# A masked depthwise 3x3 convolution on one core: other work for four engines in the last batch

**Profiler page.** The page is one execution under the profiler, slowest core; times in us unless marked ns, Lnnn a source line. Parts: engine busy times, 40 slices in busy tenths (PEclk is TensorE's granted clock), DMA queues, the critical chain, the costliest instruction groups (busy, mean ns, idle before and its releaser), DMA issues.

```text
span 1331.8 us, 8367 instructions
## 1 busy us (share of the span) xinstructions
PE 1074.7 (81%) x2720; PEld 490.5 (37%) x2720; DVE 953.7 (72%) x782; ACT 793.5 (60%) x791; POOL 19.2 (1%) x44
## 2 busy tenths in 40 slices
PE   0003988877989998887898997887788899999998
PEld 0002533433433543333333543333333354444443
DVE  0000767767788787776778886776778888999998
ACT  6877678634567777723666767753466753444443
POOL 0000000000000000000000000000000000000000
PEclk9999999999999899999999999999999999999999
DMA  8999799999999999999999999999999989998555
GB/s 356 422 417 422 299 424 423 425 424 421 417 421 399 375 422 424 418 425 424 404 424 414 375 382 422 424 423 424 424 417 415 386 328 385 387 397 327 210 203 218
DMA packets 100431, 517.64 MB, mean 389 GB/s; under 512 B 11842, under 2 KB 12738, under 8 KB 61988
## 3 DMA queue, kind: packets, MB, share of 16 engines
q1 hardware_dynamic: 45092, 315.76, 58.3%
q10 hardware_dynamic: 55296, 201.35, 37.1%
HBM read 315.74 MB, written 201.33 MB: 388 GB/s over the span
## 4 chain that ended last, share of the span: by engine, by line
DMA 58%; PE 16%; DVE 12%; ACT 9%; issue 2%; SPq 2%; ACTq 1%
DMA out_dram<-outs 52%; PE conv_ps L391 15%; DVE outs L507 9%; DMA slots<-x_dram 6%; ACT outs L353 5%; ACT slots L321 3%; DVE outs L521 3%; SPq L255 2%; ACT outs L352 1%; PE taps_ps L391 1%; ACTq L326 1%; PE hid_ps L391 0%; ACTq L329 0%; ACT L321 0%; ACT h_sb L335 0%
## 5 line engine op out<-in xcount | busy, mean ns | idle before, releaser
L391 PE MATMUL conv_ps<-slots,mats 128*128 128x510 f32 (+3 forms) x2328 | 1018.0, 594 | 120.0 <-DVE outs L521 119.7
L507 DVE SCALAR_TENSOR_TENSOR outs<-slots,taps,outs 128x1020 f32<-128x1020 f32 (+1 forms) x576 | 738.2, 1282 | 236.8 <-ACT outs L353 222.9
L391 PEld LDWEIGHTS conv_ps<-slots,mats 128*128 128x128 f32 x2328 | 442.1, 193 | 686.1 <-issue 680.4
L353 ACT ACTIVATE outs<-slots,bias_sb,taps 128x2040 f32<-128x2040 f32 x192 | 398.1, 2074 | 0.1
L321 ACT ACTIVATE slots<-slots 128x2048 f32<-128x2048 f32 x192 | 364.6, 1899 | 23.7 <-DMA slots<-x_dram 23.6
L352 ACT ACTIVATE outs<-bias_sb 128x8 f32<-128x8 f32 x192 | 41.4, 215 | 489.2 <-DMA out_dram<-outs 398.0
L521 DVE TENSOR_TENSOR outs<-outs,conv_ps 128x1024 f32<-128x1024 f32 x192 | 233.2, 1215 | 15.6 <-PE conv_ps L391 14.4
L391 PE MATMUL conv_ps<-w_sb 128*48 128x144 f32 x144 | 25.6, 340 | 117.1 <-ACT slots L321 116.9
L504 DVE TENSOR_REDUCE group_sums<-sums 128x3 f32<-128x48 f32 x4 | 0.8, 197 | 107.1 <-ACT slots L321 107.1
L391 PEld LDWEIGHTS conv_ps<-w_sb 128*48 128x48 f32 x144 | 20.1, 148 | 120.9 <-issue 116.9
L306 POOL TENSOR_SCALAR_AFFINE_SELECT mats<-taps 128x128 f32<-128x128 f32 x36 | 18.5, 536 | 1223.2 <-PE conv_ps L391 720.4
(11 more groups left out here) (21 smaller groups left out, 8.7 us busy)
## 6 DMA issues: line engine op xcount, KB each, us to landing
slots<-x_dram SPq DMA_DIRECT2D x300, 1024.0 KB, 9.8
out_dram<-outs ACTq DMA_DIRECT2D x384, 512.0 KB, 8.9
halo<-x_dram SPq DMA_DIRECT2D x12, 64.0 KB, 10.5
w_sb<-w_dram SPq DMA_DIRECT2D x2, 144.0 KB
w_sb<-w_dram SPq DMA_DIRECT2D x1, 72.0 KB
w_sb<-b_dram SPq DMA_DIRECT2D x2, 3.0 KB
bn<-gamma_dram SPq DMA_DIRECT2D x2, 0.2 KB
bn<-beta_dram SPq DMA_DIRECT2D x2, 0.2 KB
```

What stands on the lines that cost most here:

```text
L353: act.activation(rows(o, 0, ROWS, 1, W), rows(xt(n), 0, ROWS, 0, W - 1), ACT.Identity, scale=tap(n, 3), bias=bias_sb[:, g:g + 1]).then_inc ...
L391: return nc.tensor.matmul(out_ap, lhsT, rhs, start=start, stop=stop)
L507: return V.scalar_tensor_tensor(o, xr, tap(n, k), o, ALU.mult, ALU.add)
```

**Old kernel.**

| | us |
|---|---|
| median of 3 runs | 1331.41 (1328.7 to 1337.85) |
| the profiled execution | 1333.71 |
| its span | 1331.8 |
| PE busy | 1074.7 (81%) |
| DVE busy | 953.7 (72%) |
| ACT busy | 793.5 (60%) |
| GpSimd busy | 19.2 (1%) |
| DMA, mean over the span | 389 GB/s |

**Computes.**

```python
pooled = x.mean(axis=(2, 3))
t = pooled @ w1.T
t = relu(gamma * (t - running_mean) * rsqrt(running_var + 1e-5) + beta)
wt = (t @ w2.T + b2).reshape(b * 192, 1, 3, 3) * MASK   # MASK: row 0 whole, row 1 only its left tap
out = conv(x.reshape(1, b * 192, 256, 256), wt, padding=1, groups=b * 192) + bias
```

**Patch.** In the last batch, from its fifth tile on (tiles 148 to 191 of 0 to 191), a tile is made in another way:

- ACT writes the products of tap 1 for rows 4 to 7 into PSUM, and bias and left tap of all rows into a buffer z of its own.
- PE computes taps 1 and 0 (no longer 2) for rows 0 to 3.
- DVE adds tap 0 of rows 4 to 7 in PSUM, adds the last row of z to PSUM, copies the last column to the output buffer, and writes tap 2 of all rows plus PSUM to the output buffer in one instruction (two where the row above lies apart).
- GpSimd adds rows 0 to 6 of z to the output buffer. One DMA of a whole tile then stores it.

Slots 0 to 5 hold no input any more once their tiles are done: three become z buffers, three more output buffers. The 24 loads of this batch use the other 18 slots and are issued later, seven tiles' time for every five of them. The PSUM tensors are declared anew as two of 2048 elements.

```diff
--- before.py
+++ after.py
@@ -45,6 +45,17 @@
 BUSY = TPB - LEAD
 MIXED = 8
 BANK = 512
+LAST = 4
+ZS = 3
+XO = 3
+DEAD = ZS + XO
+GR = 7
+FIRST_L = NT - TPB + LAST
+LIVE = S - DEAD
 HI = 64
 KH = GPB * TAPS // 2
 PARTS = ((0, TAPS), (TAPS, KH), (KH, GPB * TAPS))
@@ -57,6 +68,16 @@
 def order(pb, kind, m):
     return pb * TPB + (m if kind == "pass" else OTHERS + m)
+def late_turn(j):
+    return NT - TPB + DEAD + (j - LEAD) * 7 // 5
+def place(b, i):
+    return S - LIVE + (i - S) % LIVE if b == B - 1 and i >= S else i % S
 def steps():
@@ -80,7 +101,7 @@
                 at[b * TPB + BUSY + k].append(nxt[k])
         else:
             for j in range(LEAD, OTHERS):
-                at[b * TPB + j - LEAD].append(("again", b, j))
+                at[late_turn(j)].append(("again", b, j))
     return before, at
@@ -92,7 +113,7 @@
 def slot_of(load):
     kind, b, m = load
-    return ring(m) if kind == "pass" else m if kind == "keep" else (KEEP + m) % S
+    return ring(m) if kind == "pass" else m if kind == "keep" else place(b, KEEP + m)
 def counts():
@@ -155,13 +176,15 @@
         h_sb = sb("h_sb", [HI + HID + 1, 1])
         GAMMA, BETA, MEAN, VAR, ROOT, RSTD, VAR_EPS, SHIFT = (bn[:, i:i + 1] for i in range(8))
-        conv_ps = [ctx.enter_context(nc.psum_tensor(f"conv_ps{i}", [P, AF], F32)) for i in range(2)]
-        hid_ps = ctx.enter_context(nc.psum_tensor("hid_ps", [P, BANK], F32))
-        taps_ps = [ctx.enter_context(nc.psum_tensor(f"taps_ps{i}", [P, BANK], F32)) for i in range(3)]
+        tile_ps = [ctx.enter_context(nc.psum_tensor(f"tile_ps{i}", [P, FREE], F32)) for i in range(2)]
+        conv_ps = [ps[:, 0:AF] for ps in tile_ps]
+        hid_ps = tile_ps[0][:, AF:AF + BANK]
+        taps_ps = [tile_ps[0][:, AF + BANK:], tile_ps[1][:, AF:AF + BANK], tile_ps[1][:, AF + BANK:]]
         landed = [sem(f"landed{i}") for i in range(S)]
-        stored = [sem(f"stored{i}") for i in range(OUT)]
+        stored = [sem(f"stored{i}") for i in range(OUT + XO)]
         const_in = sem("const_in")
         halo_in = sem("halo_in")
         cleared = sem("cleared")
@@ -182,6 +205,10 @@
         b_tap0 = sem("b_tap0")
         b_done = sem("b_done")
         done = sem("done")
+        seed_tap0 = sem("seed_tap0")
+        low_added = sem("low_added")
+        z_made = sem("z_made")
+        z_added = sem("z_added")
         def slot(s):
             return slots[:, s * FREE:(s + 1) * FREE]
@@ -190,13 +217,27 @@
             return x_g[b * GPB + i // TPG][:, (i % TPG) * FREE:(i % TPG + 1) * FREE]
         def xt(n):
-            return slot(n % TPB % S)
+            return slot(place(n // TPB, n % TPB))
         def rows(t, lo, hi, c0=0, c1=W):
             return t.rearrange("p (r w) -> p r w", w=W)[:, lo:hi, c0:c1]
+        def out_place(n):
+            if n < FIRST_L:
+                return n % OUT
+            k = (n - FIRST_L) % (OUT + XO)
+            return (FIRST_L + k) % OUT if k < OUT else k
         def out_buf(n):
-            return outs[:, n % OUT * FREE:(n % OUT + 1) * FREE]
+            k = out_place(n)
+            return outs[:, k * FREE:(k + 1) * FREE] if k < OUT else slot(ZS + k - OUT)
+        def stores_of(k, n):
+            return sum(32 if m < FIRST_L else 16 for m in range(n) if out_place(m) == k)
+        def z_buf(n):
+            return slot((n - FIRST_L) % ZS)
         def tap(n, k):
             b, g = n // TPB, n % TPB // TPG
@@ -210,7 +251,8 @@
             if n % TPG == 0:
                 return halo[:, :]
-            return xt(n - 1)[:, (ROWS - 1) * W:] if n % TPB % S == 0 else None
+            follows = place(n // TPB, n % TPB) == place(n // TPB, n % TPB - 1) + 1
+            return None if follows else xt(n - 1)[:, (ROWS - 1) * W:]
         block = ctx.enter_context(nc.Block())
@@ -219,8 +261,9 @@
             def freed(m):
-                sp.wait_ge(done, m + 1)
-                if m % TPG < TPG - 1:
+                below = m % TPG < TPG - 1
+                sp.wait_ge(done, m + 2 if below and m + 1 >= FIRST_L else m + 1)
+                if below:
                     sp.wait_ge(edge_done, m + 2)
             def load(what):
@@ -250,6 +293,9 @@
                     i = KEEP + m
                     if m < PASS and b < B - 1:
                         sp.wait_ge(pooled, order(b + 1, "pass", OTHERS - PASS + m) + 1)
+                    elif b == B - 1 and i >= S:
+                        freed(late_turn(m))
                     else:
                         freed(b * TPB + i - S)
                 sp.dma_start(slot(s), x_dram(b, i)).then_inc(landed[s], 16)
@@ -257,6 +303,8 @@
             def load_halo(g):
                 if g:
                     sp.wait_ge(edge_done, (g - 1) * TPG + 1)
+                    if (g - 1) * TPG >= FIRST_L:
+                        sp.wait_ge(done, (g - 1) * TPG + 1)
                 else:
                     sp.wait_ge(cleared, 2)
                 sp.dma_start(halo[1:P:2, :], x_rows[g][0, P - 1]).then_inc(halo_in, 16)
@@ -280,8 +328,8 @@
                     load(what)
                 if n % TPG == 4 and n // TPG + 1 < B * GPB:
                     load_halo(n // TPG + 1)
-            for k in range(OUT):
-                sp.wait_ge(stored[k], 32 * len(range(k, NT, OUT)))
+            for k in range(OUT + XO):
+                sp.wait_ge(stored[k], stores_of(k, NT))
         CONSTS = 16 * 14
         TAPS_SET = 3
@@ -291,11 +339,11 @@
             gp.memset(bn[:, :], 1.0).then_inc(cleared, 1)
             gp.memset(sums[:, :, :], 0.0).then_inc(cleared, 1)
             gp.memset(h_sb[:, :], 1.0).then_inc(ones_set, 1)
-            for gg in range(B * GPB):
+            def matrices(gg, count):
                 b, g = gg // GPB, gg % GPB
                 gp.wait_ge(taps_set, TAPS_SET * b + (1 if g == 0 else TAPS_SET))
-                for j, k in enumerate(PE_TAPS):
+                for j, k in enumerate(PE_TAPS[:count]):
                     m = 3 * gg + j
                     if m >= MATS:
                         if j < 2:
@@ -306,6 +354,18 @@
                     gp.affine_select(out=mats[:, m % MATS, :], in_=w.to_broadcast([P, P]),
                                      compare_op=ALU.is_equal, fill=0.0, base=0, pattern=[[-1, P]],
                                      channel_multiplier=1).then_inc(mats_built, 1)
+            for gg in range(B * GPB - 2):
+                matrices(gg, 3)
+            matrices(B * GPB - 2, 2)
+            for n in range(FIRST_L, NT):
+                ob, zb = out_buf(n), z_buf(n)
+                gp.wait_ge(z_made, n - FIRST_L + 1)
+                gp.wait_ge(done, n + 1)
+                gp.tensor_tensor(ob[:, 0:GR * W], ob[:, 0:GR * W], zb[:, 0:GR * W], ALU.add).then_inc(z_added, 1)
+                if n == NT - 2 * TPG + 4:
+                    matrices(B * GPB - 1, 2)
         @block.scalar
         def _(act):
@@ -352,6 +412,30 @@
                 act.activation(rows(o, 0, ROWS, 0, 1), bias_sb[:, g:g + 1].to_broadcast([P, ROWS]), ACT.Copy)
                 act.activation(rows(o, 0, ROWS, 1, W), rows(xt(n), 0, ROWS, 0, W - 1), ACT.Identity, scale=tap(n, 3),
                                bias=bias_sb[:, g:g + 1]).then_inc(started, 1)
+            def start_last(n):
+                g = n % TPB // TPG
+                s, lands = conv_load(n)
+                act.wait_ge(landed[s], lands)
+                act.wait_ge(done, n - 1)
+                x_n, z = xt(n), z_buf(n)
+                act.activation(tile_ps[n % 2][:, AF:], x_n[:, AF - W:FREE - W], ACT.Copy, scale=tap(n, 1))\
+                   .then_inc(started, 1)
+                k = n - FIRST_L
+                if k < ZS:
+                    act.wait_ge(edge_done, NT - TPB + k + 2)
+                else:
+                    act.wait_ge(z_added, k - ZS + 1)
+                act.activation(rows(z, 0, ROWS, 0, 1), bias_sb[:, g:g + 1].to_broadcast([P, ROWS]), ACT.Copy)
+                act.activation(rows(z, 0, ROWS, 1, W), rows(x_n, 0, ROWS, 0, W - 1), ACT.Identity, scale=tap(n, 3),
+                               bias=bias_sb[:, g:g + 1]).then_inc(z_made, 1)
+            def store_last(n):
+                i = n % TPG
+                act.wait_ge(z_added, n - FIRST_L + 1)
+                act.dma_start(out_g[n // TPG][:, i * FREE:(i + 1) * FREE], out_buf(n))\
+                   .then_inc(stored[out_place(n)], 16)
             act.wait_ge(cleared, 3)
             first = BEFORE[:TPB]
@@ -370,6 +454,14 @@
             for n in range(NT):
                 b, i = n // TPB, n % TPB
                 last_of_batch = i == TPB - 1
+                if n + 1 >= FIRST_L:
+                    if n + 1 < NT:
+                        start_last(n + 1)
+                    if n < FIRST_L:
+                        store(n)
+                    elif n - 2 >= FIRST_L:
+                        store_last(n - 2)
+                    continue
                 if not last_of_batch:
                     start(n + 1)
                 if i == 1:
@@ -377,13 +469,15 @@
```

(46 more changed lines are left out.)

**Effect.** New time over old: 0.9708, so faster.

| | before | after |
|---|---|---|
| median, us | 1333.93 (6 runs) | 1293.9 (6 runs, 1292.49 to 1300.08) |
| ratio | | 0.9708, 95% interval 0.9677 to 0.9738 |
| span of the profiled execution | 1331.8 | 1298.3 |
| DVE's end of tile 147 to its end of tile 191 | 228.7 | 185.0 |
| from there to the end of the span | 3.1 | 8.5 |

The kernel became 40 us faster. The two last lines are read from the timelines: the end of DVE's last instruction of a tile is its start plus its duration. Before, that is 1098.74 + 1.22 to 1327.47 + 1.22; after, 1103.59 + 1.22 to 1287.50 + 2.33. The stage gained 43.7 us and the end gave 5.4 back, net 38.3.

What follows compares the result with a forecast made beforehand. The prediction took compute to bound the last batch, with DVE pacing the new tiles at 4.25 us and DMA limiting part, mean 4.4 us. 1331 - 30 for 43 tiles + 6 for the end = 1307 us, range 1295 to 1322.

Steps and rivals of the forecast that it cites:

- compute bounds the last batch: Last batch: compute, not DMA, sets the pace; from 1220 us on DMA stands at 0.53 while PE is always busy.
- DVE would set the new pace: Changed tiles: DVE needs 4.25 us a tile, more than PE, ACT or GpSimd.
- its add of one row: DVE's add of one row of 256 in a changed tile: about 0.45 us.
- GpSimd's add of at most 4.1 us: GpSimd's add of 1792 elements a changed tile: at most 4.1 us, scaled from a 128-element select of 294 ns.
- the longer end: After DVE's last instruction: a GpSimd add of 4 us and a whole-tile store follow, some 6 us more.
- PE's tile: Changed tiles: with a third of its matmuls gone, PE goes from about 5.14 to 3.4 us a tile.
- the allowance for DMA: Changed tiles during again-loads: 1.8 MB at 393 GB/s is 4.6 us, so the mean tile was taken as 4.4 us.
- the old stage: Last 44 tiles before the change: some 225 us from 1100 us on, entered in the sum at 5.1 us a tile.
- the one tile left out: Last batch: the sum of the gain counted 43 tiles, 43 x (5.1 - 4.4) = 30 us.
- The rival that did not come: Changed tiles: GpSimd and DVE block each other at SBUF, adds 5.6 us, about 1360 us; slower by over 1%: 0.07.

**Why the prediction was wrong.**

**The main cause.** Before the change the tiles of the last batch were held by PE and DVE almost equally: PE had 5.14 us of matmuls a tile and was busy in all but 1.3 us of the stage, and DVE had 5.06 us of work, or 4.96 with the overlap of its instructions. The change took both down, PE to 3.67 us and DVE to 4.16, and the 44 changed tiles went from 228.7 to 185.0 us. Both were needed. With PE's third product put back into the changed kernel it took 1337.47 us against 1333.03 before, nothing gained; with PE's third product alone left out of the old one, 1328.54 against 1333.03. The timing of the loads alone, in the old kernel, gave 1332.08 against 1332.49. The change also gives the tiles six output buffers instead of three; what they bring was not tried by themselves.

**What held.** That compute bounds the last batch; that DVE would set the new pace (forecast 4.25 us a tile, measured 4.16 in steady tiles and 185.0 / 44 = 4.20 on average; its add of one row, put at 0.45 where a quarter of the 1024-element add's 1214 ns would be 0.30, took 0.43); GpSimd's add of at most 4.1 us (measured 4.00); the longer end, forecast 6 us, measured 8.5 - 3.1 = 5.4. Of the add, the Trainium skill, GPSIMD Engine Reference, section 3.1, gives 4497 ns for 2048 elements; scaled to 1792 that is an estimate of 3.9 us. The trace agrees, at 4.00 us. PE's tile, forecast at 3.4 us, took 3.67, still below DVE's.

**The step that failed: the allowance for DMA.** The prediction took the 393 GB/s of the stretches with a DMA share of 1.0 for all that DMA can move, found 4.6 us a tile for the 1.8 MB of one store and five sevenths of a load, and so raised the mean pace from 4.25 to 4.4. But that was no ceiling. In those stretches the old kernel's engines asked for little more: one load and one store, 2.1 MB, in 5.14 us are 408 GB/s. With PE's third product left out, and so tiles of 4.96 us, the old kernel moved 415 GB/s; the changed kernel moved 427, at a share of 1.01, and 1.8 MB / 427 GB/s is 4.2 us, as long as DVE's tile was on average. From 1110 to 1290 us DVE waited for no store, so the allowance should have been nothing. The share of busy time does not tell a full DMA from a nearly full one; the GB/s of the 40 slices of the page before, with 422 to 425 in many of them, would have warned of it:

```profile
GB/s 356 422 417 422 299 424 423 425 424 421 417 421 399 375 422 424 418 425 424 404 424 414 375 382 422 424 423 424 424 417 415 386 328 385 387 397 327 210 203 218
```

That the prediction had compute and not DMA set the old pace is right for the stage as a whole, but what it said of DMA, a share of 0.53, is from after 1220 us, when the loads are over. While they ran, ACT of the old kernel waited 73.2 us for stores to leave one of the three output buffers and DVE waited 8.6 us for ACT, so that DVE's tiles between 1105 and 1219 us were 5.4 us apart; PE, which had run ahead, lost only 1.3 us by it. Why stores were late while DMA moved less than it can stays open.

The size of the stores was no reason: with each store cut in two halves the changed kernel took 1292.78 us at 422 GB/s. That DMA is close to being the limit is real: with the loads issued one a tile instead of five in seven tiles the kernel took 1301.87 us, and DVE waited for stores in ten tiles.

**The sizes.** Forecast: 43 x (5.1 - 4.4) = 30 us off the stage. Measured: 44 x (5.20 - 4.20) = 43.7. The 13.6 us between them are the DMA allowance, 44 x 0.15 = 6.6; the old stage, which took 228.7 / 44 = 5.20 a tile and not 5.1, 44 x 0.1 = 4.4; DVE's pace, 44 x 0.045 = 2; and the one tile left out, 0.7. The old tile of 5.20 is PE's 5.14 with the 1.3 us in which PE waited for DVE and about as much that the rows do not place. Each of these terms made the gain too small, the DMA allowance most: without it the prediction's own sum is 1331 - 43 x 0.85 + 6 = 1300. With the measured gain and end it is 1331 - 43.7 + 5.4 = 1293, and the median was 1293.9, just under the range that began at 1295. The six runs of the old kernel beside it have a median of 1333.93 us, 2.5 us above that of the first three, so the measured gain of 40 us stands against a forecast one of 24.

**The rival that did not come.** The prediction feared that GpSimd and DVE would shut each other out of SBUF, from selects of up to 1361 ns against 288. In the changed kernel the add takes 3952 to 4022 ns beside a DVE that is busy for 97% of the time. What spares it is where DVE's operands lie. Every DVE instruction of the new tile reads at most one tensor from SBUF; where it reads two, the other is in PSUM. With one operand of one DVE instruction moved from PSUM to SBUF, the add took 4.97 us, that instruction 2.04 instead of 1.28, and the kernel 1327.95 us: 34 of the 40 us gone. In the first two changed tiles of that run, where it began before GpSimd's first add did, the same instruction took 1.28 us, so it is the meeting and not the operand by itself that costs. The Trainium skill, SBUF — State Buffer, section "Who interferes with whom", says that a DVE instruction with at most one SBUF input does not contend with GpSimd (outside its two-port modes), and that one with two does with a GpSimd instruction that reads SBUF, as the add does. Both sides of that agree with the runs, at 4.00 and 4.97 us. The old kernel's taps had both tensors in SBUF; that its long selects came from them was not tried, but they were no sign for the new tiles. So accumulating in PSUM is not a detail: one DVE operand back in SBUF takes away most of what GpSimd's help brings.

**What to carry to other kernels.**

When two engines stand at nearly the same pace, relieving one shows next to nothing (4.5 us here, against 40 for both); plan the change for both and price the stage by the larger of the new ones. In this kernel GpSimd adds in parallel with a full DVE as long as each DVE instruction reads at most one tensor from SBUF. Before putting a limit on DMA, divide the bytes of a tile by the time that the engines need for it: a share of 1.0 beside a rate near that demand does not show a limit. Look for higher rates elsewhere in the profile, and space prefetches so that their sum with the stores stays under the highest.

**What else the hardware showed.**

In the profiled execution after, PE's granted clock fell between the batches. First the kernel before, then the kernel after:

```profile
1074.00:1078.00 4.00, 4.00 (x27) 3.60 (x27) 0.75 (x1) 3.03 (x5) 0.79 (x3) 1.00 1.02 400
1078.00:1082.00 4.00, 4.00 (x20) 2.17 (x18) 3.40 (x4) 1.52 (x1) 0.00 (x0) 1.00 0.75 310
```

```profile
1074.00:1078.00 4.00, 3.75 (x32) 3.27 (x33) 1.43 (x2) 2.04 (x7) 0.78 (x3) 0.73 0.96 372
1078.00:1082.00 4.00, 4.00 (x14) 2.96 (x13) 2.74 (x3) 3.34 (x3) 0.00 (x0) 0.50 0.87 275
```

0.50 is the lower level, 1.2 GHz. PE had stood idle 1.59 us just before, waiting for ACT's last sums, against 1.11 us in the trace before. The length of that wait alone does not decide it: the old kernel with only its loads spread waited 1.10 us there, and its granted clock then fell to 0.59 from 1076 to 1080 us. So the fall does not belong to the change either, and what brings it on stays open. DVE's last add of the batch's first tile began at 1086.55 instead of 1081.70, 4.85 us later; 1.6 us of that lay before the fall, as PE's work on the last sums began at 1074.19 instead of 1072.60. Such stretches may be one part of why executions of one kernel differ by several us.
